# Five of eight routed experts on their 512 slots instead of on every token

## The diff under test

Experts 0, 1 and 7 of the second mixture still run over all tokens. For experts 2 to 6, GpSimd scatters each normalised row, with the token's number and its eight weights behind it (521 values), to a table in memory at 512 x expert + slot: twenty indirect DMAs, one per tile and choice, and what has no such place is dropped. x goes to memory (`totals`) after the bias product. Each of the five experts then loads its 512 rows, turns them on TensorE, runs both products on 512 columns or four tiles of 128 rows, scales the results by the weight in the row, and four indirect DMAs add them to `totals`. The rows lie in two buffers, the results in one. Before expert 7's outputs x is loaded back. The table's empty rows (zeros, and token numbers past the end) are written during the attention heads of the first layer.

```diff
+SLOT_TILES = CAPACITY // 128
+RELOADS = [(0, 4), (4, 4), (8, 2)]
@@ stage_heads, SyncE (new)
+            for part in range(CAPACITY // NOBODY):
+                sp.wait_ge(blank, 2 + part)
+                for row in range(part * NOBODY, CAPACITY * len(SPARSE), CAPACITY):
+                    sp.dma_start(sorted_rows[CAPACITY * FIRST + row:CAPACITY * FIRST + row + NOBODY].rearrange("(s p) d -> p s d", p=128),
+                                 m.empty[:]).then_inc(emptied, 16)
...
@@ stage_routed_experts (new): SyncE
+            def take_rows(e):
+                i = nth(e)
+                if i >= 2:
+                    sp.wait_ge(added, 16 * SLOT_TILES * (i - 1))
+                    sp.wait_ge(rows_turned, KC * (i - 1))
+                    sp.wait_ge(result, SLOT_TILES * (i - 1))
+                sp.dma_start(h.taken[:, i % 2], sorted_rows[CAPACITY * e:CAPACITY * (e + 1)].rearrange("(s p) d -> p s d", p=128)).then_inc(
+                    taken[i % 2], 16)
+            load_weights(2)
+            load_weights(3)
+            sp.wait_ge(sorted_done, 16 * 2 * T)
+            take_rows(FIRST)
+            take_rows(FIRST + 1)
+            sp.wait_ge(eo_out, DENSE_BEFORE["bias"] + T)
+            for rows in SPANS:
+                sp.dma_start(totals[0:N].rearrange("(t p) d -> p t d", p=P)[rows], c.x[rows]).then_inc(kept, 16)
+            for e in range(4, EXPERTS):
+                load_weights(e)
+                if e in SPARSE:
+                    take_rows(e)
+            sp.wait_ge(added, 16 * SLOT_TILES * len(SPARSE))
+            for k, (t0, n) in enumerate(RELOADS):
+                for rows in SPANS:
+                    sp.dma_start(c.x[rows, t0:t0 + n], totals[0:N].rearrange("(t p) d -> p t d", p=P)[rows, t0:t0 + n]).then_inc(reloaded[k], 16)
...
@@ GpSimd
+            def add_results(e):
+                i = nth(e)
+                if i:
+                    pool.wait_ge(added, 16 * SLOT_TILES * i)
+                for k in range(SLOT_TILES):
+                    pool.wait_ge(result, SLOT_TILES * i + k + 1)
+                    nc.gpsimd.indirect_dma_start(
+                        totals, bass.IndirectOffsetOnAxis(ap=h.taken[:, i % 2, k, D:D + 1].bitcast(I32), axis=0), h.results[:, k, :],
+                        None, compute_op=ALU.add).then_inc(added, 16)
+            weights_low(0)
...
+            weights_low(1)
+            pool.wait_ge(placed, 3)
+            for t in range(T):
+                for a in range(2):
+                    nc.gpsimd.indirect_dma_start(
+                        sorted_rows, bass.IndirectOffsetOnAxis(ap=h.places[:, a, t:t + 1], axis=0), h.rows[:, t, :], None,
+                        bounds_check=CAPACITY * EXPERTS - 1, oob_is_err=False).then_inc(sorted_done, 16)
+            weights_low(2)
+            weights_low(3)
+            pool.wait_ge(kept, 32)
+            for e in SPARSE:
+                add_results(e)
+                if e + 2 < EXPERTS:
+                    weights_low(e + 2)
@@ TensorE
+            def turn_rows(e):
+                i = nth(e)
+                pe.wait_ge(taken[i % 2], 16 * (i // 2 + 1))
+                for k in range(KC):
+                    wait_for_slot("turn", KC * i + k)
+                    for t in range(SLOT_TILES):
+                        ins = nc.tensor.transpose(c.ps[:, bank("turn", KC * i + k), 128 * t:128 * t + 128],
+                                                  h.taken[:, i % 2, t, 128 * k:128 * k + 128], c.ident[:, :])
+                    ins.then_inc(rows_turned, 1)
...
+            turn_rows(FIRST)
+            for e in SPARSE:
+                hidden(e)
+                if e + 1 in SPARSE:
+                    turn_rows(e + 1)
+                sparse_outputs(e)
+            for e in BACK_DENSE:
+                hidden(e)
+                outputs(e)
@@ VectorE
+            def take_results(e):
+                i = nth(e)
+                if i:
+                    v.wait_ge(added, 16 * SLOT_TILES * i)
+                for k in range(SLOT_TILES):
+                    at = SLOT_TILES * i + k
+                    v.wait_ge(out_made, at + 1)
+                    nc.vector.tensor_scalar(h.results[:, k, :], c.ps[:, bank("out", at), :], h.taken[:, i % 2, k, D + 1 + e:D + 2 + e],
+                                            None, ALU.mult).then_inc(result, 1)
...
```

More of the change, by code:

```diff
@@ L60, in __init__ @@
         self.named = 0
-        self.adj = sb("adj", [128, T, N], F32R)
         self.x = sb("x", [128, T, D], F32)
@@ L1052, in chain @@
     return link
+CAPACITY = 512
+EXPERTS = 8
+ROW = D + 1 + EXPERTS
+FRONT_DENSE, SPARSE, BACK_DENSE = (0, 1), (2, 3, 4, 5, 6), (7,)
+FIRST = SPARSE[0]
+SLOT_TILES = CAPACITY // 128
+NOWHERE = 65536.0
+NOBODY = 256
+RELOADS = [(0, 4), (4, 4), (8, 2)]
 KEYS = [(0, 512), (512, 512), (1024, N - 1024)]
@@ L1137, in place_heads @@
         self.quotients = sb("quotients", [128, N])
+        self.empty = sb("empty", [128, NOBODY // 128, ROW])
 def stage_project(c, m, g, b, gain_loads, weights, kept):
@@ L1312, in _, with stage_heads @@
             invert(2 * T - 1)
-def stage_heads(c, m, wo, turned_counts):
+def stage_heads(c, m, wo, turned_counts, sorted_rows, totals):
     nc = c.nc
@@ L1323, in stage_heads @@
              "weighed", "taken", "inverted", "divided"))
-        counts_back, loaded_wo = map(c.semaphore, ("counts_back", "loaded_wo"))
+        counts_back, loaded_wo, blank, emptied = map(c.semaphore, ("counts_back", "loaded_wo", "blank", "emptied"))
         block = s.enter_context(nc.Block())
@@ L1330, in _ @@
                 sp.dma_start(c.adj[span].bitcast(F32), turned_counts[span]).then_inc(counts_back, 16)
+            for part in range(CAPACITY // NOBODY):
[3 more added lines that the diff above has]
+                                 m.empty[:]).then_inc(emptied, 16)
+                sp.dma_start(totals[N + part * NOBODY:N + (part + 1) * NOBODY].rearrange("(s p) d -> p s d", p=128),
+                             m.empty[:, :, 0:D]).then_inc(emptied, 16)
             sp.wait_ge(turned, 6 * PAIRS)
@@ L1333, in _ @@
             sp.wait_ge(counts_back, 32)
+            sp.wait_ge(emptied, 16 * (len(SPARSE) + 1) * (CAPACITY // NOBODY))
             sp.wait_ge(loaded_wo, 16)
@@ L1385, in _ @@
             diagonal(0)
+            nc.gpsimd.memset(m.empty[:], 0.0).then_inc(blank, 1)
+            pool.wait_ge(blank, 1)
+            nc.gpsimd.iota(m.empty[:, :, D].bitcast(I32), [[128, NOBODY // 128]], base=N, channel_multiplier=1).then_inc(blank, 1)
             for h in range(HEADS):
+                if h == 2:
+                    pool.wait_ge(emptied, 16 * (len(SPARSE) + 1))
+                    nc.gpsimd.iota(m.empty[:, :, D].bitcast(I32), [[128, NOBODY // 128]], base=N + NOBODY,
+                                   channel_multiplier=1).then_inc(blank, 1)
                 if h and h % 2 == 0:
@@ L1625, in _ @@
             invert(HEADS - 1, 2)
-CAPACITY = 512
-EXPERTS = 8
 HID_TILES = [(f, c0, n) for c0, n in COLS for f in range(2)]
@@ L1648, in __init__ @@
         self.logits = sb("logits", [P, T, 8])[:, :, :]
[L1649 to L1652, removed]
+        self.gelu = spare[:, 0:2 * CAPACITY].rearrange("p (a n) -> p a n", a=2)
+        self.b2 = spare[0:8, 1024:1024 + D]
+        self.work = spare[0:P, 1600:3500]
+        self.lt = spare[0:8, 3500:3500 + N]
     def place(self, nc, ctx, name):
@@ L1678, with stage_experts @@
 TURN_AFTER, TURN_AT, BIAS_AFTER = 0, 4, 1
-def stage_experts(c, m, w1_d, w2_d, b2_d, route, reload, store):
+def stage_experts(c, m, w1_d, w2_d, b2_d, reload):
     nc = c.nc
@@ L1692, in stage_experts @@
     with ExitStack() as s:
-        (loaded0, loaded1, loaded_x, loaded_b, consts, zeroed, gate_split, gated, step, selected, exped, counted, weighted, split_high,
+        (loaded0, loaded1, loaded_x, loaded_b, zeroed, gate_split, gated, step, exped, weighted, split_high,
          split_low, hid_made, gelued, hid_high, hid_low, eo_made, eo_out, turned, turn_high, turn_low, bias_split) = map(c.semaphore, (
-             "loaded0", "loaded1", "loaded_x", "loaded_b", "consts", "zeroed", "gate_split", "gated", "step", "selected", "exped",
-             "counted", "weighted", "split_high", "split_low", "hid_made", "gelued", "hid_high", "hid_low", "eo_made", "eo_out",
+             "loaded0", "loaded1", "loaded_x", "loaded_b", "zeroed", "gate_split", "gated", "step", "exped", "weighted", "split_high",
+             "split_low", "hid_made", "gelued", "hid_high", "hid_low", "eo_made", "eo_out",
              "turned", "turn_high", "turn_low", "bias_split"))
@@ L1699, in stage_experts @@
         loaded = (loaded0, loaded1)
-        stored, aggregated = map(c.semaphore, ("stored", "aggregated"))
+        aggregated = c.semaphore("aggregated")
         block = s.enter_context(nc.Block())
@@ L1705, in eo_before @@
             return T * e + (T if e > BIAS_AFTER else 0)
[L1707 to L1711, removed]
         @block.sync
@@ L1723, in _ @@
```

(105 more changed lines are left out.)

311 lines of the change are left out of this document (added).

## The program it belongs to

```python
logits = flat @ router_w                       # 1250 x 8
sel_logits, expert_idx = jax.lax.top_k(logits, 2)
weights = jax.nn.softmax(sel_logits, axis=-1)
...
slot = jnp.arange(se.shape[0], dtype=jnp.int32) - offsets[se]
keep = slot < cap                              # cap = 512
sw = jnp.where(keep, sw, 0.0)
expert_inputs = jnp.zeros((E, cap, Hc), flat.dtype).at[se, slot].set(sx, mode='drop')
h = jax.nn.gelu(jnp.einsum('ech,ehf->ecf', expert_inputs, w1) + b1[:, None, :])
out = jnp.einsum('ecf,efh->ech', h, w2) + b2[:, None, :]
...
combined = jnp.zeros((n, Hc), out.dtype).at[st].add(gathered)
x = x + combined
```

## Where the time went without the edit

| | |
|---|---|
| time, median of 3 (lowest to highest) | 1767.49 us (1765.53 to 1769.63) |
| the profiled execution: time, span | 1766.8 us, 1765.1 us |
| granted TensorE clock, mean | 0.961 of full speed |
| TensorE matmuls busy in the span | 1590.5 us, 90% |
| VectorE, ScalarE, GpSimd busy | 858.8, 574.7, 404.3 us |
| 1500 to 1550 us: matmuls busy, clock | 34.75 us, 0.84 |
| 1550 to 1600 us: matmuls busy, clock | 49.50 us, 0.99 |
| 1600 to 1700 us: matmuls busy, clock | 100.00 us, 1.00 |
| 1700 to 1765 us: matmuls busy, clock | 60.82 us, 1.00 |

### Its profile

How to read it: one execution, slowest core, us unless ns; L and a number is a source line. 1 busy time by engine, 2 the same in 40 slices (tenths; PEclk the granted TensorE clock), 3 DMA queues, 4 the chain that set the end, 5 groups by cost and what they waited for, 6 DMA issues and landing times. The chain is left out here.

```text
span 1765.1 us, 22043 instructions
## 1 busy us (share of the span) xinstructions
PE 1590.5 (90%) x7422; PEld 1283.8 (73%) x7422; DVE 858.8 (49%) x1593; ACT 574.7 (33%) x1108; POOL 404.3 (23%) x420
## 2 busy tenths in 40 slices
PE   3877789879999996988889989999988999699999
PEld 1433588759999775766667765888978886588897
DVE  8888555463223246134554622554452433545444
ACT  4820221421211103343556443332414221423241
POOL 5999000311111002231222212121205000212120
PEclk9999899989999998997999999999999999899999
DMA  2031300410000003014000014010001000301001
GB/s 66 16 70 36 95 24 1 128 63 25 25 30 1 0 1 106 24 47 96 1 0 1 25 49 96 35 47 27 1 1 56 25 1 0 97 24 41 32 0 59
DMA packets 72750, 64.95 MB, mean 37 GB/s; under 512 B 42807, under 2 KB 54969, under 8 KB 72523
## 3 DMA queue, kind: packets, MB, share of 16 engines
q1 hardware_dynamic: 72648, 63.58, 13.2%
HBM read 45.95 MB, written 11.37 MB: 32 GB/s over the span
## 5 line engine op out<-in xcount | busy, mean ns | idle before, releaser
L1672 PE MATMUL ps<-mix_split,mix_hid 128*125 128x512 f32 x960 | 228.1, 397 | 4.1 <-DVE mix_coef L1922 4.1
L1672 PE MATMUL ps<-mix_y,mix_split 128*128 128x416 f32 (+1 forms) x1152 | 221.6, 352 | 1.3 <-ACT mix_nat L1856 1.3
L1672 PEld LDWEIGHTS ps<-mix_y,mix_split 128*128 128x128 f32 x1152 | 215.8, 188 | 5.3 <-ACT mix_nat L1856 1.6
L1672 PEld LDWEIGHTS ps<-mix_split,mix_hid 128*125 128x125 f32 x960 | 179.3, 187 | 48.2 <-DVE mix_coef L1922 4.2
L1672 PE MATMUL ps<-graph_w,graph_xt 128*125 128x512 f32 x720 | 177.3, 405 | 16.4 <-issue 11.9
L1672 PEld LDWEIGHTS ps<-graph_w,graph_xt 128*125 128x125 f32 x720 | 136.4, 191 | 51.2 <-issue 12.1
L1948 DVE SCALAR_TENSOR_TENSOR x<-ps,mix_coef,x 125x512 f32<-125x512 f32 x160 | 119.6, 749 | 83.6 <-PE ps L1672 83.4
L238 POOL TENSOR_SCALAR local_hot<-iota,lcol 125x125 bf16<-125x125 int16 x228 | 153.6, 694 | 17.7 <-POOLq L125 17.7
L1749 POOL TENSOR_TENSOR mix_split<-mix_raw,mix_split 128x1024 fp32r<-128x1024 f32 x32 | 77.1, 2429 | 341.5 <-ACT mix_split L1836 341.5
L255 DVE TENSOR_SCALAR code_hot<-iota,gcol 125x500 bf16<-125x500 int16 x450 | 145.0, 395 | 20.8 <-PE ps L282 20.2
L1478 PE MATMUL ps<-attention_probs,attention_v 125*128 125x250 f32 (+3 forms) x352 | 132.0, 459 | 0.5
(11 more groups left out here) (361 smaller groups left out, 2262.8 us busy)
## 6 DMA issues: line engine op xcount, KB each, us to landing
mix_raw<-in_L_ffn_W SPq DMA_DIRECT2D x16, 512.0 KB
mix_raw<-in_L_ffn_w SPq DMA_DIRECT2D x16, 512.0 KB, 5.5
adj<-counts SPq DMA_DIRECT2D x25, 218.8 KB
adj<-turned_counts SPq DMA_DIRECT2D x1, 5468.8 KB
turned_counts<-graph_other SPq DMA_DIRECT2D x20, 218.8 KB
first_nat<-in_L_gnn_Ws_neigh SPq DMA_DIRECT2D x3, 1024.0 KB
first_nat<-in_L_gnn_Ws_self SPq DMA_DIRECT2D x3, 1024.0 KB
x<-in_x SPq DMA_DIRECT2D x1, 2240.0 KB
```

What stands on the lines that cost most here:

```text
L1672: ins = nc.tensor.matmul(ps, l, r, start=(k == 0), stop=(k == len(pairs) - 1))
```

## Forecast, written ahead of the run

The prediction took TensorE to bound the second mixture: 69 us removed, less 16 (row waits), 3 (eviction), 8 (scatters) and 1 (routing), gives 41 us net. It forecast 1727 us, 8 times in 10 between 1700 and 1758.

## Measured

Run time went down by 1.5%.

The changed kernel takes 1740.31 us (median of 4, 1739.54 to 1745.23) against 1766.58 us beside it (median of 4): ratio 0.9854, 95% interval 0.9832 to 0.9877, 26.3 us less.

A forecast was written before the change was run, and what follows sets the result against it.

The forecast's parts named there:

- TensorE sets the pace: Second mixture: TensorE bounds it, nine tenths busy or more from the second slice on; five experts on 512 slots remove 69 us.
- an expert over all tokens: Second mixture, TensorE: one dense expert costs (115.3 + 112) / 8 = 28.4 us of output and hidden products.
- An expert on 512 slots: Second mixture, TensorE: 48 matmuls of 512 columns, 11.5 us, plus 3 us for 16 transposes, 14.5 us in all.
- Waits for the rows of experts 4, 5 and 6: Row loads wait for a buffer freed by adds of two experts earlier: 5 us three times, 16 us in all.
- the round trip: From the last output product: scaling 0.7 us, add some 4, 1 MB load 5.0; 10 to 11 us, 5.8 covered.
- The add: Adding an expert's results in memory: issues and lands in some 4 us, by estimate.
- Scatters: Twenty on GpSimd beside expert 0's outputs, 1 to 2.5 us each; between 0 and 18 us show, 8 taken.
- routing arithmetic: More routing arithmetic on VectorE costs 1 us.
- the named way to slower: Scatter and add hold GpSimd 5 us each, first rows 60 us late, experts wait some 20: about 1800 us; slower 0.09.
- First eviction: Turning the first rows for the 512-slot experts exposes an eviction, 3 us.
- the reload of x before expert 7: Before expert 7: 1 MB, 5 us, hidden behind that expert's 14 us of hidden products.
- the forecast gain of 41 us: Whole kernel: 69 us off TensorE less 16 for row waits, 3 for eviction, 8 for scatters, 1 for routing.

## Looking back

### Why the prediction came out 13 us too low

Forecast were 1727 us with a range of 1700 to 1758; measured were 1740.31, so direction and range hold. If only a gain of 2% or more is called faster, though, 1.5% is "the same", which was given 0.03 although the range reached to 0.5% under the time before. The main cause of what was measured: five experts on 512 slots need far less of TensorE, but three of them then wait for a round trip through memory, since the buffer into which an expert's rows are loaded is only free when the results of two experts earlier have been added. With a third row buffer, and nothing else changed, the kernel took 1719.72 us, 0.9725 of the time before, where the change as it was stood at 0.9854.

- **TensorE sets the pace, and an expert over all tokens costs it 28.4 us.** Held: 27.6 us each in the trace of before (137.9 / 5), with no idle time in them. An expert on 512 slots was put at 14.5 us. With the waits taken away (third row buffer, and GpSimd's weight halves moved behind VectorE's low halves) one came every 13.5 us at the full clock, 14 us less per expert. Five times that is 70 us; with its ends, the stage of the five experts became 63.9 us shorter in that run (74.0 after 137.9).
- **Waits for the rows of experts 4, 5 and 6: 16 us forecast, 25.2 measured.** The mechanism was right; the step that failed is the round trip, taken too short: 10 to 11 us from the last output product, of which 5.8 were to be covered by other products, against 14.75 (1615.5, when the outputs of expert 2 leave TensorE, to 1630.25, when rows are turned again). The add was taken as one of 4 us. Four are issued one after the other on GpSimd, 1.85 us or a little more apart, the fourth at 1619.27; it lands 5.4 us later, and the next turn starts 5.5 us after that.
- **Scatters 8 us and routing arithmetic 1 us forecast, next to nothing measured.** No row of before priced a scatter, so 1 to 2.5 us each was a guess. The twenty scatters started 1.50 us apart, 1547.9 to 1576.6, and the first rows were in place when TensorE came to turn them at 1595.56, after a wait of 0.19 us for something else. The wait for the routing arithmetic ahead of expert 0's outputs is 4.1 us in both kernels, and from the start of the router logits to the first instruction of TensorE behind the bias product it took 80.4 us against 78.9. These errors went the other way and hid some of the first. Nor did the named way to slower come about, 5 us of GpSimd for every scatter and add: they took 1.20 and 1.55.
- **First eviction (the first turned rows, out of the matmuls' result buffers) 3 us, and the reload of x before expert 7 hidden.** Both held: 2.4 us of wait measured, and expert 7's products ran from 1706.68 to the end without a wait.
- **Left out: VectorE beside GpSimd.** VectorE makes the low half of the hidden values from two operands in SBUF, while GpSimd makes the low halves of the next weights in two subtractions back to back. Beside them one VectorE instruction took 5.62 us (1644.58 to 1650.20, GpSimd from 1644.42 to 1649.64); with GpSimd held back until VectorE had written its low halves, none of the five experts' took over 0.69. The Trainium skill, page "SBUF — State Buffer", section "Who interferes with whom", says that a VectorE instruction with two SBUF inputs and a GpSimd instruction which reads SBUF exclude each other, and that the one that issues second blocks until the first ends. The trace agrees on the blocking, and here VectorE got no turn between the two GpSimd instructions. The order cannot be read from the starts on record: at 1619.83 VectorE's starts 0.44 us ahead of GpSimd's, and yet it was VectorE that took 6.20 us (the first of the two instructions in the line below). Whichever starts first, VectorE's instruction ends 0.56 us behind GpSimd's second in all four cases among the five experts.

```profile
1619.83 6.80 DVE L2400 TENSOR_TENSOR mix_hid<-routed_spare,mix_hid 128x512 fp32r<-128x512 f32 x2 [3.38 <-ACT mix_hid L2308]
1620.27 5.20 POOL L2133 TENSOR_TENSOR mix_split<-mix_raw,mix_split 128x1024 fp32r<-128x1024 f32 x2
...
1644.42 5.22 POOL L2133 TENSOR_TENSOR mix_split<-mix_raw,mix_split 128x1024 fp32r<-128x1024 f32 x2
...
1644.58 5.62 DVE L2400 TENSOR_TENSOR mix_hid<-routed_spare,mix_hid 128x512 fp32r<-128x512 f32 x1 [3.38 <-ACT mix_hid L2308]
```

In the change this shows as 5.1 us before expert 6's outputs; the other cases lie under the waits for rows. With three row buffers they came out at each of experts 3 to 6 (waits of 2.3 to 3.9 us), and holding GpSimd back then took the kernel from 0.9725 to 0.9663. The trace of before had the sign: the low halves of 418 columns averaged 1246 ns beside 593 for those of 416.

- **Left out: the clock.** Before, the five experts ran at a granted clock of 1.00. With waits of 8 to 9 us between bursts it was 0.80 over experts 4 to 6: a mean of stretches at 2.4 GHz (1.00 from 1640.3 to 1645.8) and of stretches at 1.2 behind each wait (0.50 from 1630.25 to 1633.50), where sixteen transposes took 3.67 us instead of 1.91. The five experts' products kept TensorE busy for 77.9 us; with the waits gone (third row buffer, GpSimd held back), for 68.4. So 9.5 us went to slower matmuls. Unneeded matmuls put into the three waits raised the clock over experts 4 to 6 to 0.93 and shortened that piece from 68.2 to 64.6 us, in one profiled execution of each; in the time of the whole kernel (1738.57 us) that could not be told from noise, so a price of the clock by itself is not shown there.

The account of the five experts: 137.9 us before, less 77.9 of busy and 33.2 of idle TensorE after (25.2 for rows, 5.1 behind the long low half, 2.4 for the first eviction, 0.5 small), gives 26.8, and 26.3 were measured for the kernel. That the forecast gain of 41 us missed by only 14.7 is in part luck: waits and clock were short by 24.3 us (9.2 for rows, 5.1 and 0.5 for waits not thought of, 9.5 for slower matmuls), while the terms priced too high give back 9.6 (8 for the scatters, 1 for the routing, 0.6 for the eviction). The expert over all tokens and the one on 512 slots were both put some 0.8 us too dear (28.4 for 27.6, and 14.5 for 68.4 / 5), which cancels.

Of the waits and the slow clock, 37.1 us went with the third row buffer and GpSimd held back together (the stage of 111.1 us became 74.0, in the fastest execution of that kernel; the whole kernel, by its ratio to the one before, became about 34 us shorter). What splits the third buffer's gain, 22.8 us by the ratios, into its adds and its loads was not tried by itself; in the change, the chain of one period gives the adds 11.0 us (1637.84 to 1648.83) and the load 5.2.

### What to carry to other kernels

When the work of a step is cut to half, look again at every round trip that the long step used to hide: sum it link by link, all of a serial engine's instructions included, and set it against the new step; a buffer is not free when its data is used but when the last thing that hangs on it (here a few token numbers beside the rows) has been read. By the traces, waits of 8 to 9 us on TensorE were paid twice here, once in length and once in the clock of what followed. And a cost hidden under the longest wait, such as an instruction stretched by another engine, is tested only after that wait is gone: GpSimd held back by itself left the kernel at 1739.45 us, which is not apart from 1740.31, and on top of the third buffer it gave 11 us.

### What the runs showed of the hardware

- An indirect DMA of 125 rows of 2084 bytes occupied GpSimd for 1.2 us and the next began 1.50 us after it; one that adds 128 rows of 2 KB in memory 1.55 us, 1.85 apart, and landed 4.9 us after its issue (median).
- VectorE's subtraction of two SBUF operands, 0.69 us alone, waited out two GpSimd subtractions in a row, 5.6 us and, at the most, 6.2, also where its record starts 0.44 us before theirs; it ended 0.56 us behind the second.
- With waits of 8 to 9 us on TensorE between bursts of some 16 us the mean granted clock of the stretch was 0.80; with matmuls in the waits and about 3 us left of each it was 0.93.
